# Differential attention kernel: a pair's transposes in the mix's PSUM bank, logits three steps later, joint score maxima in two slots of two banks, three single logit banks

## The chip, the core and the metric

The kernel runs on one NeuronCore of a Trainium2 chip. The metric is the device time of one execution in microseconds (us), lower is better. The profile is of one execution, by the hardware profiler.

## What is computed

The reference is a stack of four transformer-like layers, each with an attention part and a feed-forward part, over 16 sequences of 512 positions and width 256. The change touches one part of the second layer, its differential attention:

```python
q = q.reshape(B, N, H, 2, HD)      # H = 16 heads, two halves, HD = 8
k = k.reshape(B, N, H, 2, HD)
v = v.reshape(B, N, H, 2 * HD)
lam = exp(sum(lambda_q1 * lambda_k1)) - exp(sum(lambda_q2 * lambda_k2)) + LAMBDA_INIT
def sdpa(qi, ki):
    s = einsum("bnhd,bmhd->bhnm", qi, ki) * scale
    return einsum("bhnm,bmhe->bhne", softmax(s, axis=-1), v)
o = sdpa(q[..., 0, :], k[..., 0, :]) - lam * sdpa(q[..., 1, :], k[..., 1, :])
o = rms_norm(o, sub_norm_w) * (1.0 - LAMBDA_INIT)
return o @ w_proj.T + b_proj
```

B = 16, N = 512. Every head has two softmaxes, one for each half of its queries and keys, over 512 x 512 scores.

## The kernel before, in words

The whole reference is one program, stage after stage. The stage of this text is the function `phase_c1b` (L1054 on), and its tiles carry the prefix c1b in the profile. An earlier stage has split queries and keys into three bfloat16 parts; here six products of parts stand as 48 rows per half (`KROWS`), half 0 on partitions 0 to 47 and half 1 from 64, so that one matmul per half gives scores near float32.

Work is cut in **units**. A sequence has 64 of them (`UNITS`): 16 heads by 4 blocks of 128. The stage walks through **steps** s. At each step every engine does its share for that s, in the order written out by hand in one loop per engine, with semaphores between them.

- **Scores.** At step s < 1024, TensorE computes the scores of unit s, 128 queries by 512 keys, one matmul for each half (L1208). VectorE takes the maximum over the keys (L1336).
- **Groups.** After 16 units (`GSTEPS`, four heads) VectorE splits the negated maxima into three bfloat16 parts (`split_max`, L1358 to L1362). At the step with s % 16 == 1 TensorE transposes them (tile "maxima", L1216), VectorE copies them out (L1342), and one step later ScalarE issues two DMAs (L1289) that put them as three extra rows under the queries. The semaphores `max_in` tell that they landed.
- **Logits.** At step s = u + `LAG` (23 before) TensorE computes unit u once more, now with keys on partitions and with the maxima's rows (51 rows, L1248), so that the maximum is already subtracted. ScalarE takes the exponential (L1297) into the ring `pT` of 16 slots. The first unit of a group waits for `max_in`.
- **Mix.** Every two units, `mix(w)` multiplies four probabilities (two heads of a pair, two halves) with the values, on 32 columns of the array each, accumulating in bank 7 over the four key blocks of the pair (L1262). A column of ones gives the softmax's sum as well.
- **Pair.** After eight units bank 7 holds a pair of heads. ScalarE copies it to `ao` (L1312), TensorE transposes it in four pieces (tile "pair", L1222), ScalarE copies the result to `ot` (L1306).
- **End of a sequence.** Counting from `last_pair`, the step of the sequence's last pair tile: reciprocals of the sums on VectorE two steps later, GpSimd's products and squares, the mean at +12 (`SQUARES`), a square root on ScalarE with its table load at +13, further products, tile "oT" (L1227) at +19, projection tile "proj" (L1234) at +22, and the store.
- **Gathers.** SP issues 24 DMAs for the queries and keys of sequence n + 1 (L1153) when the probabilities of sequence n - 1 are done.

PSUM has eight banks. Before: banks 0 to 2 are a ring for all tiles made by `tile()` (scores of each half, maxima, pair, oT, proj), in the order of `tiles(s)`; banks 3 and 4, and 5 and 6, hold the two halves of a unit's logits, in turn; bank 7 the mix. A tile waits until the tile three before it is read: by VectorE (`tile_done`), or for a pair by ScalarE (`pair_done`).

TensorE's order in a step before: the two score halves, logits, other tiles, mix. ScalarE's: DMAs of the group, exponential, copy of the pair tile made a step ago, copy of the mix.

```python
for s in range(steps):
    for t in tiles(s)[:2]:
        tile(*t)
    u = s - LAG
    if 0 <= u < units:
        logits(u)
    for t in tiles(s)[2:]:
        tile(*t)
    if u >= 4 and (u - 4) % 2 == 0 and (u - 4) // 2 < units // 2:
        mix((u - 4) // 2)
```

Of the kernel before, what the change touches and what calls it, by code (L numbers as in the profile page):

```python
# [13 lines left out]
P = 128  # L14
B, S, DM = 16, 512, 256
Q = S // P
# [870 lines left out]
LAG = GSTEPS + 7  # L887
RING = 16
PAIR_AT, SQUARES, OT_AT, PROJ_AT = 14, 12, 19, 22
# [164 lines left out]
def phase_c1b(nc, c, d, count=B):  # L1054

    with ExitStack() as ctx:
# [23 lines left out]
        ao = ph.sb("ao", [P, 4, S])  # L1080
# [11 lines left out]
         tile_done, pair_done, logit_made, prob_made, mixed, mixed_read, rates_made, sums_read, squares_made,  # L1092
         mean_made, root_made, scale_made, scaled) = (ph.counter(n) for n in (
             "consts_in", "ones_set", "values_set", "ident_set", "lam_step", "lam_exp", "v_in", "v_ready", "stored", "max_split",
             "max_remainder", "tile_made", "tile_done", "pair_done", "logit_made", "prob_made", "mixed",
# [17 lines left out]
        def tiles(s):  # L1113

            out = [("score", s // UNITS, 2 * (s % UNITS) + half) for half in range(2) if s < units]
            if group_at(s) is not None:
                out += [("maxima", group_at(s), 0)]
            p = (s - LAG - PAIR_AT) // (2 * Q)
            if 0 <= p < pairs and s == pair_tile_step(p):
                out += [("pair", p, 0)]  # L1120
            for n in range(run):
                if s == last_pair[n] + OT_AT:
                    out += [("oT", n, 0), ("oT", n, 1)]
                if s == last_pair[n] + PROJ_AT:
                    out += [("proj", n, 0), ("proj", n, 1)]
            return out

        order = [t[0] for s in range(steps) for t in tiles(s)]
        pair_counts = [sum(k == "pair" for k in order[:i + 1]) for i in range(len(order))]

        def tiles_until(step):
            return sum(len(tiles(s)) for s in range(step + 1))

        def done_until(step):
            return sum(t[0] != "pair" for s in range(step + 1) for t in tiles(s))
# [6 lines left out]
        with nc.Block() as block:  # L1142
# [16 lines left out]
            def _(sp):  # L1159
# [14 lines left out]
                for n in range(1, run):  # L1174
                    if n >= 2:
                        sp.wait_ge(prob_made.sem, UNITS * (n - 1))
# [11 lines left out]
            def _(pe):  # L1188
                made = 0

                def tile(kind, n, k):
                    nonlocal made
                    bank, slot = made % 3, n % 2
                    if made >= 3:
                        if order[made - 3] == "pair":
                            pe.wait_ge(pair_done.sem, pair_counts[made - 3])
                        else:
                            pe.wait_ge(tile_done.sem, made - 2 - pair_counts[made - 3])
                    if kind == "score":
                        k, half = k // 2, k % 2  # L1200
# [4 lines left out]
                        elif k == 0:  # L1205
                            pe.wait_ge(qk_in[slot].sem, 16 * GATHERS * ((n + 1) // 2 if slot else n // 2))
                        rows = slice(HALF * half, HALF * half + KROWS)
                        last = nc.tensor.matmul(ps[:, bank, :], qs[rows, slot, head, m * P:(m + 1) * P],  # L1208
                                                ks[rows, slot, head, :], start=True, stop=True)
# [9 lines left out]
                    elif kind == "pair":  # L1219
                        pe.wait_ge(mixed_read.sem, n + 1)  # L1220
                        for q in range(Q):
                            last = nc.tensor.transpose(ps[:, bank, q * P:(q + 1) * P], ao[:, n % 4, q * P:(q + 1) * P], ident[:, :])  # L1222
                    elif kind == "oT":
                        pe.wait_ge(scaled.sem, 2 * (n + 1))
                        oq = oh[:, :, :].rearrange("p (q h) e -> p q (h e)", q=Q)
                        for q in range(Q):
                            last = nc.tensor.transpose(ps[:, bank, q * P:(q + 1) * P], oq[:, q, k * P:(k + 1) * P], ident[:, :])  # L1227
                    else:
# [3 lines left out]
                        for q in (2 * k, 2 * k + 1):  # L1232
                            for kk in range(KD):
                                last = nc.tensor.matmul(ps[:, bank, q % 2 * DM:(q % 2 + 1) * DM], oT[:, kk, q * P:(q + 1) * P],  # L1234
# [4 lines left out]
                def logits(u):  # L1239
# [4 lines left out]
                    if u >= 2:  # L1244
                        pe.wait_ge(prob_made.sem, u - 1)
                    for half in range(2):
                        rows = slice(HALF * half, HALF * half + KROWS + SPLIT)
                        last = nc.tensor.matmul(ps[:, 3 + 2 * (u % 2) + half, :], ks[rows, n % 2, head, m * P:(m + 1) * P],  # L1248
                                                qs[rows, n % 2, head, :], start=True, stop=True)
                    logit_made(last)  # L1250

                def mix(w):

                    m = w % Q
                    pe.wait_ge(prob_made.sem, 2 * w + 2)
                    if m == 0 and w >= Q:
                        pe.wait_ge(mixed_read.sem, w // Q)
# [8 lines left out]

                for s in range(steps):

                    for t in tiles(s)[:2]:
# [4 lines left out]
                    for t in tiles(s)[2:]:  # L1274
                        tile(*t)
                    if u >= 4 and (u - 4) % 2 == 0 and (u - 4) // 2 < units // 2:
                        mix((u - 4) // 2)

            @block.scalar
            def _(act):  # L1280
                for s in range(steps):
# [10 lines left out]
                    if 0 <= u < units:  # L1292
                        act.wait_ge(logit_made.sem, u + 1)
                        t, bank = 2 * u, 3 + 2 * (u % 2)
                        if t >= RING:
                            act.wait_ge(mixed.sem, (t - RING) // 4 + 1)
                        prob_made(nc.scalar.activation(pT[:, t % RING:t % RING + 2, :], ps[:, bank:bank + 2, :], ACT.Exp, scale=HD ** -0.5))  # L1297
                    for t in tiles(s - 1) if s else []:
# [1419 lines left out]
```

## Time and profile before

| what | us |
|---|---|
| median of 3 runs | 7250.43 (7244.36 to 7258.05) |
| profiled execution, its own time | 7258.62 |
| its span | 7257.0 |
| TensorE busy in the span | 5812.1 (80%) |
| VectorE busy | 3813.1 (53%) |
| ScalarE busy | 2709.7 (37%) |
| GpSimd busy | 1033.8 (14%) |

The span is the time from the first to the last recorded instruction. In the profile PE is TensorE's matmuls, PEld its weight loads, DVE VectorE, ACT ScalarE, POOL GpSimd, SP SyncE; ACTq and SPq are DMA-issuing instructions on those engines. A row's idle time is what the engine stood just before the instruction, and the name behind the arrow what ended it. Matmuls that run side by side, as the two halves of the scores do, count once in a busy time. The granted clock is a share of 2.4 GHz; its two levels are 1.00 and 0.50 (1.2 GHz).

### The profile page before, as it was taken

The page shows a single profiled execution, that of the slowest core. Times are in us where ns is not written, and L with a number is a line of the kernel's source. Part 1 is how long each engine was busy: PE and PEld are TensorE (multiplying, and loading weights), DVE is VectorE, ACT ScalarE, POOL GpSimd, SP SyncE. Part 2 cuts the span into 40 slices and gives each one's busy share as a digit, 9 for nine tenths or more (in the row PEclk, how much of TensorE's full clock was granted, in tenths as well). Part 3 has the DMA queues.
Part 4 walks back from the last instruction along what each step waited for, and adds up shares of the span by engine and source line. Part 5 has one row for each costly group of instructions (what it writes and reads, how often), then busy time and mean ns, then how long its engine had stood idle before and what let it go on. Part 6 is the DMA issues. An engine that isn't in the chain of part 4 may idle for free. (4 is left out here: it accounts for less than half of the span.)

```text
span 7257.0 us, 71631 instructions
## 1 busy us (share of the span) xinstructions
PE 5812.1 (80%) x24900; PEld 2952.0 (41%) x24900; DVE 3813.1 (53%) x8244; ACT 2709.7 (37%) x3560; POOL 1033.8 (14%) x720
## 2 busy tenths in 40 slices
PE   5876887777677777777876989599979968698998
PEld 3544453234112111121213444356645644355567
DVE  5776774124677767676773323255445547422221
ACT  3443443125365656565663323132223314111100
POOL 2232322024011010101010111000000000211112
PEclk8888888989788888898898999799989989899999
DMA  0000003666332232323211111000000003222245
GB/s 22 19 13 13 19 19 103 194 196 207 75 35 37 31 41 26 44 28 42 30 25 54 66 54 64 34 12 18 9 15 12 12 24 121 81 85 69 81 118 139
DMA packets 369001, 415.12 MB, mean 57 GB/s; under 512 B 25696, under 2 KB 342880, under 8 KB 368480
## 3 DMA queue, kind: packets, MB, share of 16 engines
q1 hardware_dynamic: 360608, 392.58, 22.0%
q0 software_dynamic: 6144, 16.79, 0.8%
q8 instruction: 181, 2.97, 0.2%
q10 hardware_dynamic: 1920, 1.57, 0.1%
q14 instruction: 148, 1.21, 0.1%
HBM read 289.75 MB, written 119.54 MB: 56 GB/s over the span
## 5 line engine op out<-in xcount | busy, mean ns | idle before, releaser
L1336 DVE TENSOR_REDUCE c1b_mx<-c1b_psum 128x1 f32<-128x512 f32 x2048 | 1282.8, 684 | 480.2 <-PE c1b_psum L1208 479.5
L1297 ACT ACTIVATE c1b_pT<-c1b_psum 128x1024 f32<-128x1024 f32 x1024 | 1029.1, 1025 | 729.1 <-PE c1b_psum L1248 693.0
L1208 PE MATMUL c1b_psum<-c1b_ks,c1b_qs 48*128 48x512 bf16 x2048 | 613.3, 426 | 366.8 <-ACT c1b_ot L1306 198.1
L1208 PEld LDWEIGHTS c1b_psum<-c1b_ks,c1b_qs 48*128 48x128 bf16 x2048 | 140.8, 96 | 1209.8 <-DVE c1b_mx L1336 738.7
L1262 PE MATMUL c1b_psum<-c1b_pT,c1b_v 128*32 128x512 f32 x4096 | 627.9, 683 | 0.7 <-ACT c1b_ao L1312 0.6
L1248 PE MATMUL c1b_psum<-c1b_qs,c1b_ks 51*128 51x512 bf16 x2048 | 527.4, 419 | 104.0 <-DMA c1b_qs<-c1b_mT 101.0
L2491 PE MATMUL d_psum<-d_xT,d_w 128*128 128x512 f32 x1024 | 446.2, 596 | 1.8 <-DVE d_xT L2510 1.8
L622 POOL TENSOR_TENSOR a_gm<-a_gm,a_t 128x512 f32<-128x512 f32 x240 | 323.6, 1348 | 156.9 <-DVE a_t L610 130.2
L610 DVE SCALAR_TENSOR_TENSOR a_t<-a_ex,a_bdt,a_psum 128x128 f32<-128x128 f32 x1024 | 278.7, 343 | 91.0 <-PE a_psum L588 41.8
L2518 ACT ACTIVATE d_gate<-d_psum 128x512 f32<-128x512 f32 x128 | 76.4, 597 | 628.6 <-PE d_psum L2491 628.6
L2491 PEld LDWEIGHTS d_psum<-d_xT,d_w 128*128 128x128 f32 x1024 | 196.0, 192 | 242.9 <-issue 242.2
L2529 DVE TENSOR_TENSOR d_hT<-d_gate,d_psum 128x512 f32<-128x512 f32 x128 | 87.9, 687 | 362.6 <-PE d_psum L2491 362.6
L2592 PE MATMUL e_psum<-e_eo,e_sel 128*128 128x256 f32 x1024 | 226.7, 385 | 35.3 <-DMA e_eo<-scratch_eo 35.3
L2008 PE MATMUL c_psum<-c_down,c_r 128*128 128x256 f32 x1024 | 233.5, 381 | 24.1 <-DVE c_r L1991 24.1
L1975 PE MATMUL c_psum<-c_xnT,c_up 128*128 128x512 f32 x512 | 247.7, 606 | 0.0
L1579 PE MATMUL c_psum<-c_fT,c_w 128*128 128x512 f32 x512 | 228.3, 599 | 19.9 <-DVE c_fT L1559 13.5
L2210 POOL TENSOR_TENSOR c_u<-c_u,c_u 128x512 f32<-128x512 f32 x16 | 20.2, 1265 | 1553.3 <-DVE c_u L2204 1553.3
L375 PE MATMUL a_psum<-a_xnT,a_w_in 128*128 128x512 f32 x512 | 239.0, 600 | 0.0
L1986 ACT ACTIVATE c_r<-c_psum 128x512 f32<-128x512 f32 x192 | 110.9, 592 | 314.3 <-PE c_psum L1978 271.0
L1600 PE MATMUL c_psum<-c_hT,c_w 128*128 128x512 f32 x512 | 224.7, 592 | 0.0
L2592 PEld LDWEIGHTS e_psum<-e_eo,e_sel 128*128 128x128 f32 x1024 | 198.1, 194 | 63.9 <-DMA e_eo<-scratch_eo 36.1
L2502 PE MATMUL d_psum<-d_w,d_hT 128*128 128x256 f32 x1024 | 223.7, 379 | 0.0
(396 smaller groups left out, 9689.0 us busy)
## 6 DMA issues: line engine op xcount, KB each, us to landing
b_w<-in_w SPq DMA_DIRECT2D x64, 1024.0 KB, 10.3
scratch_qk_parts<-c1a_parts SPq DMA_DIRECT2D x64, 384.0 KB, 2.6
c_x<-scratch_x SPq DMA_DIRECT2D x48, 512.0 KB, 4.0
d_w<-in_w SPq DMA_DIRECT2D x48, 512.0 KB, 6.2
c1b_qs<-scratch_qk_parts SPq DMA_DIRECT2D x180, 128.0 KB
c1b_ks<-scratch_qk_parts SPq DMA_DIRECT2D x180, 128.0 KB
c_w<-in_w SPq DMA_DIRECT2D x16, 1024.0 KB, 8.0
scratch_x<-c_x SPq DMA_DIRECT2D x32, 512.0 KB, 2.9
```

The lines of the kernel that those rows point to most:

```text
L375: last = nc.tensor.matmul(ps[:, bank, :], w_in[:, k, e * P:(e + 1) * P], xnT[:, k, :], start=k == 0, stop=k == KD - 1)
L610: last = nc.vector.scalar_tensor_tensor(t1[:, n % RT, cut], ex[:, n % RE, cut], bdt[:, q, n:n + 1], ps[:, spread[n % 2], cut], ALU.mult, A ...
L622: summed(nc.gpsimd.tensor_tensor(gm[:, :], gm[:, :], t1[:, n % RT, :], ALU.add))
L1208: last = nc.tensor.matmul(ps[:, bank, :], qs[rows, slot, head, m * P:(m + 1) * P], ks[rows, slot, head, :], start=True, stop=True)
L1248: last = nc.tensor.matmul(ps[:, 3 + 2 * (u % 2) + half, :], ks[rows, n % 2, head, m * P:(m + 1) * P], qs[rows, n % 2, head, :], start=True ...
L1262: last = nc.tensor.matmul(ps[32 * i:32 * i + 32, 7, :], v1[:, n % 2, m, head, :], pT[:, (4 * w + i) % RING, :], start=m == 0, stop=m == Q - 1,
L1297: prob_made(nc.scalar.activation(pT[:, t % RING:t % RING + 2, :], ps[:, bank:bank + 2, :], ACT.Exp, scale=HD ** -0.5))
L1336: tile_done(nc.vector.tensor_reduce(mx[:, g % 2, m, head % GH, half:half + 1], ps[:, bank, :], AX.X, ALU.max, negate=True))
L1975: last = nc.tensor.matmul(ps[:, b2 + e % 2, :], w, xnT[:, k, :], start=k == 0, stop=k == KD - 1)
L2008: last = nc.tensor.matmul(ps[:, b0 + q // 2, q % 2 * DM:(q % 2 + 1) * DM], r2[:, e, q * P:(q + 1) * P], w, start=e == 0, stop=e == N - 1)
L2491: last = nc.tensor.matmul(ps[:, bank + i % 2, :], w[:, j % 2, k, f * P:(f + 1) * P], xT[:, j % 2, k, h * 512:(h + 1) * 512], start=k == 0, ...
L2592: last = nc.tensor.matmul(ps[:, b0 + q // 2, q % 2 * DM:(q % 2 + 1) * DM], sel[:, e, q * P:(q + 1) * P], eo[:, e, :], start=e == 0, stop=e ...
```

## The change

Five things, all in `phase_c1b`:

1. The lag between scores and logits is 26 steps instead of 23, and a pair's transposes come at LAG + 11 instead of LAG + 14 (so at the same s).
2. Banks 0 to 3 are two slots of two banks for the tiles of `tile()`. A score tile is now both halves, and one VectorE instruction takes both maxima. Tile "oT" and tile "proj" are one of two banks each, with one VectorE instruction for each. A tile waits for the tile two before it.
3. Logits use banks 4, 5 and 6, one half in each in turn. Each half has its own semaphore steps and its own exponential of 512.
4. A pair's transposes go to bank 7, where its mix was, behind the copy to `ao` (2 slots instead of 4). The next pair's first mix waits for the copy out of the transposes (`pair_done`).
5. The four mixes of a pair stand at units 6, 7, 9 and 10 counted from the pair's first (before every second unit), the copy of the mix in the step of the fourth, transposes and their copy one step later.

```diff
-LAG = GSTEPS + 7
+LAG = GSTEPS + 10
-PAIR_AT, SQUARES, OT_AT, PROJ_AT = 14, 12, 19, 22
+MIX_AT, PAIR_AT, SQUARES, OT_AT, PROJ_AT = (6, 7, 9, 10), 11, 12, 19, 22
...
-            out = [("score", s // UNITS, 2 * (s % UNITS) + half) for half in range(2) if s < units]
+            out = [("score", s // UNITS, s % UNITS)] if s < units else []
...
+        def mix_at(s):
+            p, r = divmod(s - LAG - MIX_AT[0], 2 * Q)
+            return Q * p + MIX_AT.index(r + MIX_AT[0]) if 0 <= p < pairs and r + MIX_AT[0] in MIX_AT else None
...
                 def tile(kind, n, k):
-                    bank, slot = made % 3, n % 2
-                    if made >= 3:
-                        if order[made - 3] == "pair":
-                            pe.wait_ge(pair_done.sem, pair_counts[made - 3])
-                        else:
-                            pe.wait_ge(tile_done.sem, made - 2 - pair_counts[made - 3])
+                    bank, slot = 2 * (made % 2), n % 2
+                    if made >= 2:
+                        pe.wait_ge(tile_done.sem, made - 1)
...
+                        for half in range(2):
+                            rows = slice(HALF * half, HALF * half + KROWS)
+                            last = nc.tensor.matmul(ps[:, bank + half, :], qs[rows, slot, head, m * P:(m + 1) * P],
+                                                    ks[rows, slot, head, :], start=True, stop=True)
...
                 def logits(u):
-                    if u >= 2:
-                        pe.wait_ge(prob_made.sem, u - 1)
                     for half in range(2):
+                        t = 2 * u + half
+                        if t >= 3:
+                            pe.wait_ge(prob_made.sem, t - 2)
                         rows = slice(HALF * half, HALF * half + KROWS + SPLIT)
-                        last = nc.tensor.matmul(ps[:, 3 + 2 * (u % 2) + half, :], ks[rows, n % 2, head, m * P:(m + 1) * P],
-                                                qs[rows, n % 2, head, :], start=True, stop=True)
-                    logit_made(last)
+                        logit_made(nc.tensor.matmul(ps[:, 4 + t % 3, :], ks[rows, n % 2, head, m * P:(m + 1) * P],
+                                                    qs[rows, n % 2, head, :], start=True, stop=True))
                 def mix(w):
-                    pe.wait_ge(prob_made.sem, 2 * w + 2)
+                    pe.wait_ge(prob_made.sem, 4 * w + 4)
                     if m == 0 and w >= Q:
-                        pe.wait_ge(mixed_read.sem, w // Q)
+                        pe.wait_ge(pair_done.sem, w // Q)
...
+                def pair(p):
+                    pe.wait_ge(mixed_read.sem, p + 1)
+                    for q in range(Q):
+                        last = nc.tensor.transpose(ps[:, 7, q * P:(q + 1) * P], ao[:, p % 2, q * P:(q + 1) * P], ident[:, :])
+                    turned(last)
                 for s in range(steps):
-                    for t in tiles(s)[:2]:
+                    for t in tiles(s)[:1]:
                         tile(*t)
...
-                    if u >= 4 and (u - 4) % 2 == 0 and (u - 4) // 2 < units // 2:
-                        mix((u - 4) // 2)
+                    if mix_at(s) is not None:
+                        mix(mix_at(s))
+                    if pair_at(s) is not None:
+                        pair(pair_at(s))
...
             def _(act):
-                        prob_made(nc.scalar.activation(pT[:, t % RING:t % RING + 2, :], ps[:, bank:bank + 2, :], ACT.Exp, scale=HD ** -0.5))
+                        for t in (2 * u, 2 * u + 1):
+                            act.wait_ge(logit_made.sem, t + 1)
+                            if t >= RING:
+                                act.wait_ge(mixed.sem, (t - RING) // 4 + 1)
+                            prob_made(nc.scalar.activation(pT[:, t % RING, :], ps[:, 4 + t % 3, :], ACT.Exp, scale=HD ** -0.5))
+                    w, p = mix_at(s), pair_at(s)
+                    if w is not None and w % Q == Q - 1:
+                        act.wait_ge(mixed.sem, w + 1)
+                        mixed_read(nc.scalar.copy(ao[:, w // Q % 2, :], ps[:, 7, :]))
+                    if p is not None:
+                        act.wait_ge(turned.sem, p + 1)
+                        pair_done(nc.scalar.copy(
+                            ot[:, :, h:h + 2, :, :].rearrange("p q h c e -> p q (h c e)"),
+                            ps[:, 7, :].rearrange("p (q r) -> p q r", q=Q)))
...
             def _(dve):
-                        tile_done(nc.vector.tensor_reduce(mx[:, g % 2, m, head % GH, half:half + 1], ps[:, bank, :],
+                        tile_done(nc.vector.tensor_reduce(mx[:, g % 2, m, head % GH, :], ps[:, bank:bank + 2, :],
                                                           AX.X, ALU.max, negate=True))
```

## Rows read from the trace of the kernel before

**Rows 1.** The tile's view of c1b_psum: durations ns min/median/max, first and last start us

```profile
L1208 PE MATMUL c1b_psum<-c1b_ks,c1b_qs x2048: 376/387/631, 1863.6 to 3838.7; 48*128 48x512 bf16 x187
```

**Rows 2.** Busy time by engine in a stretch of the stage, granted clock, DMA share, GB/s

```profile
1910.00:3729.00 1819.00, 1407.45 (x8497) 352.19 (x8496) 1305.66 (x2282) 1098.06 (x1208) 189.69 (x99) 0.87 0.29 35
```

**Rows 3.** Groups by line, 1900 to 3850 us: busy us, mean ns, idle before and releaser

```profile
L1336 DVE TENSOR_REDUCE c1b_mx<-c1b_psum 128x1 f32<-128x512 f32 x2000 | 1253.8, 684 | 480.2 <-PE c1b_psum L1208 479.5
...
L1297 ACT ACTIVATE c1b_pT<-c1b_psum 128x1024 f32<-128x1024 f32 x1009 | 1014.6, 1024 | 728.9 <-PE c1b_psum L1248 693.0 <-DVE c1b_mx L1336 13.3 <-issue 1.0
```

**Rows 4.** Timeline: start us, us, engine, line, what, count, idle before and releaser

```profile
2625.93 0.39 PE L1208 MATMUL c1b_psum<-c1b_ks,c1b_qs 48*128 48x512 bf16 x2
...
2626.16 0.38 PE L1248 MATMUL c1b_psum<-c1b_qs,c1b_ks 51*128 51x512 bf16 x2
...
2626.35 2.48 DVE L1336 TENSOR_REDUCE c1b_mx<-c1b_psum 128x1 f32<-128x512 f32 x4 [0.22 <-PE c1b_psum L1208]
...
2627.10 0.39 PE L1208 MATMUL c1b_psum<-c1b_ks,c1b_qs 48*128 48x512 bf16 x1 [0.35 <-DVE c1b_mx L1336]
...
2627.70 0.65 PE L1222 MATMUL c1b_psum<-c_ident,c1b_ao 128*128 128x128 f32 x4
...
2628.28 1.06 PE L1262 MATMUL c1b_psum<-c1b_pT,c1b_v 128*32 128x512 f32 x8
...
2629.28 0.39 PE L1208 MATMUL c1b_psum<-c1b_ks,c1b_qs 48*128 48x512 bf16 x2
...
2630.85 0.58 ACT L1306 COPY c1b_ot<-c1b_psum 128x512 f32<-128x512 f32 x1
...
2631.48 0.39 PE L1208 MATMUL c1b_psum<-c1b_ks,c1b_qs 48*128 48x512 bf16 x2 [1.60 <-ACT c1b_ot L1306]
```

**Rows 5.** Waits, 1900 to 3850 us: us in total, times, longest

```profile
PE c1b_psum L1208 <- ACT c1b_ot L1306: 198.1, 124, 1.6
...
PE c1b_psum L1248 <- DMA c1b_qs<-c1b_mT: 101.0, 16, 9.3
```

**Rows 6.** Timeline of TensorE: three successive starts of a pair's transposes

```profile
2214.79 0.66 PE L1222 MATMUL c1b_psum<-c_ident,c1b_ao 128*128 128x128 f32 x4
...
2227.30 0.66 PE L1222 MATMUL c1b_psum<-c_ident,c1b_ao 128*128 128x128 f32 x4
...
2240.59 0.66 PE L1222 MATMUL c1b_psum<-c_ident,c1b_ao 128*128 128x128 f32 x4
```

**Rows 7.** Timeline: issue of the second group's maxima on ScalarE, and TensorE's logits behind

```profile
2164.32 1.50 ACTq L1289 DMA_DIRECT2D c1b_qs<-c1b_mT  x2
...
2179.70 0.61 PE L1248 MATMUL c1b_psum<-c1b_qs,c1b_ks 51*128 51x512 bf16 x2 [6.85 <-DMA c1b_qs<-c1b_mT]
```

**Rows 8.** Windows: one at the low and one at the full granted clock

```profile
2174.60:2188.10 13.50, 8.40 (x33) 1.33 (x34) 4.94 (x8) 4.35 (x5) 0.00 (x0) 0.50 0.72 77
...
2205.50:2270.00 64.50, 50.81 (x348) 14.20 (x348) 51.10 (x89) 43.19 (x48) 0.00 (x0) 1.00 0.03 10
```

**Rows 9.** Groups by line and form: a 1024-wide read of PSUM on VectorE

```profile
L858 DVE TENSOR_TENSOR b_hb<-b_psum,b_w1b 16x1024 f32<-16x1024 f32 x32 | 38.8, 1211 | 130.4 <-PE b_psum L817 130.4
```

**Rows 10.** Timeline of ScalarE: a group's two DMA issues and four exponentials

```profile
2610.96 1.81 ACTq L1289 DMA_DIRECT2D c1b_qs<-c1b_mT  x2
...
2612.88 3.77 ACT L1297 ACTIVATE c1b_pT<-c1b_psum 128x1024 f32<-128x1024 f32 x4 [1.48 <-PE c1b_psum L1248]
```

**Rows 11.** Timeline of VectorE: start of the maxima's splitting, and the next reductions

```profile
2607.37 0.18 DVE L1358 CAST c1b_mparts<-c1b_mx 128x32 bf16<-128x32 f32 x1
...
2608.14 2.48 DVE L1336 TENSOR_REDUCE c1b_mx<-c1b_psum 128x1 f32<-128x512 f32 x4
```

**Rows 12.** Timeline of TensorE at the low clock: mix, scores, logits

```profile
2184.46 1.94 PE L1262 MATMUL c1b_psum<-c1b_pT,c1b_v 128*32 128x512 f32 x8
...
2186.33 0.61 PE L1208 MATMUL c1b_psum<-c1b_ks,c1b_qs 48*128 48x512 bf16 x2
...
2186.73 0.64 PE L1248 MATMUL c1b_psum<-c1b_qs,c1b_ks 51*128 51x512 bf16 x2
```

More of the change, by code:

```diff
@@ L1113, in tiles, with done_until, pair_at @@
         def tiles(s):
-            out = [("score", s // UNITS, 2 * (s % UNITS) + half) for half in range(2) if s < units]
+            out = [("score", s // UNITS, s % UNITS)] if s < units else []
             if group_at(s) is not None:
                 out += [("maxima", group_at(s), 0)]
-            p = (s - LAG - PAIR_AT) // (2 * Q)
-            if 0 <= p < pairs and s == pair_tile_step(p):
-                out += [("pair", p, 0)]
             for n in range(run):
                 if s == last_pair[n] + OT_AT:
-                    out += [("oT", n, 0), ("oT", n, 1)]
+                    out += [("oT", n, 0)]
                 if s == last_pair[n] + PROJ_AT:
-                    out += [("proj", n, 0), ("proj", n, 1)]
+                    out += [("proj", n, 0)]
             return out
-        order = [t[0] for s in range(steps) for t in tiles(s)]
-        pair_counts = [sum(k == "pair" for k in order[:i + 1]) for i in range(len(order))]
-        def tiles_until(step):
+        def done_until(step):
             return sum(len(tiles(s)) for s in range(step + 1))
-        def done_until(step):
-            return sum(t[0] != "pair" for s in range(step + 1) for t in tiles(s))
+        def pair_at(s):
+            p = (s - LAG - PAIR_AT) // (2 * Q)
+            return p if 0 <= p < pairs and s == pair_tile_step(p) else None
+        def mix_at(s):
+            p, r = divmod(s - LAG - MIX_AT[0], 2 * Q)
+            return Q * p + MIX_AT.index(r + MIX_AT[0]) if 0 <= p < pairs and r + MIX_AT[0] in MIX_AT else None
         def unit(u):
@@ L1225, in tile @@
                         oq = oh[:, :, :].rearrange("p (q h) e -> p q (h e)", q=Q)
-                        for q in range(Q):
-                            last = nc.tensor.transpose(ps[:, bank, q * P:(q + 1) * P], oq[:, q, k * P:(k + 1) * P], ident[:, :])
+                        for kk in range(KD):
+                            for q in range(Q):
+                                last = nc.tensor.transpose(ps[:, bank + kk, q * P:(q + 1) * P], oq[:, q, kk * P:(kk + 1) * P], ident[:, :])
                     else:
@@ L1231, in tile @@
                         pe.wait_ge(tile_done.sem, done_until(last_pair[n] + OT_AT))
-                        for q in (2 * k, 2 * k + 1):
+                        for q in range(Q):
                             for kk in range(KD):
-                                last = nc.tensor.matmul(ps[:, bank, q % 2 * DM:(q % 2 + 1) * DM], oT[:, kk, q * P:(q + 1) * P],
+                                last = nc.tensor.matmul(ps[:, bank + q // 2, q % 2 * DM:(q % 2 + 1) * DM], oT[:, kk, q * P:(q + 1) * P],
                                                         w_proj[:, kk, :], start=kk == 0, stop=kk == KD - 1)
@@ L1292, in _ @@
                     if 0 <= u < units:
[L1293 to L1296, printed above, removed]
-                        prob_made(nc.scalar.activation(pT[:, t % RING:t % RING + 2, :], ps[:, bank:bank + 2, :], ACT.Exp, scale=HD ** -0.5))
-                    for t in tiles(s - 1) if s else []:
-                        if t[0] == "pair":
-                            p = t[1]
-                            at = tiles_until(s - 2) + [k[0] for k in tiles(s - 1)].index("pair")
-                            act.wait_ge(tile_made.sem, at + 1)
-                            n, h = p // (HEADS // 2), 2 * (p % (HEADS // 2))
-                            if n and h == 0:
-                                act.wait_ge(sums_read.sem, 2 * n)
-                            pair_done(nc.scalar.copy(
-                                ot[:, :, h:h + 2, :, :].rearrange("p q h c e -> p q (h c e)"),
-                                ps[:, at % 3, :].rearrange("p (q r) -> p q r", q=Q)))
```

41 lines of the change are left out of this document (15 added, 26 removed).

## The prediction

> **What bounds the kernel now.** I first took the share of the span that the change can touch. The differential attention stage (tiles c1b) writes its first score tile at 1863.6 us and its last at 3838.7 [rows 1]: 1975.1 us for 16 sequences, 123.4 us each of 64 units (a unit is one head's block of 128 queries, both halves). In its middle no engine is full: of 1819 us TensorE is busy 1407, VectorE 1306, ScalarE 1098 [rows 2]. So waits between engines set the pace, and the groups by line say where: VectorE's maximum sits idle 480 us for TensorE's scores, ScalarE's exponential 693 us for TensorE's logits [rows 3].
>
> Then the order of time. In two ordinary units [rows 4] TensorE issues both score matmuls (2625.93), 0.23 us later both logits, and VectorE starts 0.42 us after the scores' start. It reduces four halves in 2.48 us and then idles 0.22; TensorE waits 0.35 us for a bank before the fourth half. The two units take 3.35 us (to 2629.28), with 1.00 for the mix and 0.58 for a pair's transposes in it, against 2.48 of VectorE's work. Every eight units the pair comes: its tile takes one of the three score banks, ScalarE copies it out only behind the next unit's exponential (ends 2631.43), and TensorE stands 1.60 us (2631.48). That wait sums to 198 us over 124 pairs [rows 5]. The starts of the pairs' transposes give the whole rhythm: 12.5 us from 2214.79 to 2227.30, 13.3 to 2240.59, the latter with a group's maxima; these two values return through the stage wherever nothing special falls in [rows 6]. A sequence has four of each, 103.2 us; the other 20.2 of its 123.4 are special events: one wait of some 6.85 us for the DMA that brings the maxima while the next sequence is gathered [rows 5, 7], TensorE at 1.2 GHz behind it [rows 8], the square root's tables, the output transposes and projection.
>
> **The change, part by part, in the time of one block of eight units.**
>
> *Joint maxima.* 16 reductions become 8 of twice the width. Back to back the single ones stand (2.48 - 0.68)/3 = 0.60 us apart [rows 4]. A 1024-wide read of PSUM on VectorE takes 1.21 [rows 9], 0.53 more than 0.68, so the joint ones should stand 0.60 + 0.53 = 1.13 apart: 9.05 us a block for 9.6. The bounds are 1.07 (fixed part wholly hidden) and 1.21 (nothing overlapped). The Trainium skill, page "VectorE: DVE Perf Modes", section "The DRAIN you can't avoid", says the next operation starts only when the pipeline is empty; by that the joint ones stand 1.21 apart, 0.64 us more a block and 80 us in all. The reductions at 0.60 for a duration of 0.68 contradict it, so 1.13 stays.
>
> *Two slots of two banks.* TensorE needs unit s-2 reduced before it writes unit s. A slot comes free 1.21 + 0.07 after a reduction starts, the next scores are readable 0.42 later, 1.70 in all, and VectorE has 2.26 us of work in two slots: 0.56 us of slack. The halves' matmuls always start together again (they did so only when both banks were free), and the 0.35 wait has no place.
>
> *Pair in the mix's bank.* It leaves the score rotation, and the 1.60 us stand goes: 198 us over the stage if nothing takes its place. The new queue in bank 7 is mix 4, copy out, transposes, copy out, next mix. The copy starts when the last mix ends; the scores and logits of the next unit (0.45) lie over its 0.58, so the transposes are late by some 0.2. The next mix is three units later and finds the bank free. Both ScalarE copies stay (2 x 0.5). The mixes move from every second unit to offsets 6, 7, 9, 10: two come in adjacent units.
>
> *Single logit banks.* One exponential of 1024 becomes two of 512. Four wide ones take 3.77, so 0.92 apart, of duration 1.02 [rows 10]; a 512-wide copy takes 0.58 [rows 4], so 0.92 - 0.44 = 0.48 apart: ScalarE 16 x 0.48 + 1.0 = 8.7 us a block for 8.3. Bounds: 0.43 (no fixed part) and 0.58. What is queued behind the new waits: the second half's logits now wait for the first exponential of the unit before, with the mix and the next scores behind them on TensorE.
>
> *Sum for a block without a group.* TensorE: plain unit 0.45, unit with mix 0.45 + 1.00, pair unit 0.45 + 0.58: 3 x 0.45 + 4 x 1.45 + 1.03 = 8.2. VectorE 9.05, ScalarE 8.7: VectorE is the bound, narrowly. Two mixes in a row (2.9) overrun two reductions (2.26) by 0.64, more than the 0.56 of slack. I worked the eight units through with the handovers (0.42 from a matmul's start to its reader, 0.07 from a reader's end to the writer). The first mix couple costs nothing. Between the couples ScalarE, nearly full, finishes the exponential that the second logits wait for some 0.5 us late, ahead of a mix: VectorE then idles 0.23 behind the first mix of the second couple, 0.30 behind the second, 0.30 behind the pair's transposes. 9.05 + 0.83 = 9.9 us for 12.5.
>
> *Block with a group.* VectorE adds 0.77 of splitting [rows 11] and some 0.4 for the copy of the turned maxima, which before lay in its idle time. The maxima tile must now wait until the unit just ahead is reduced, with a mix behind it. ScalarE then issues the two DMAs, 1.81 us [rows 10], ahead of its exponentials; the second logits behind wait for them, and a mix and the next scores behind those. Worked from the start of the last reduction of the group: splitting to 2.0 us, the next unit reduced at 3.2, maxima turned from 3.3, mix to 4.5, copy of the maxima to 4.7, DMAs to 6.5, first exponential to 7.2, logits and mix to 8.5, scores readable at 8.9, where VectorE has been done since 7.2: 1.7 idle. 9.9 + 1.2 + 1.7 = 12.8 us for 13.3. Nearly all of the gain is lost here; this is my least certain term.
>
> *Logits three steps later.* The 30-packet transfer issued at 2164.32 lets TensorE go on at 2179.70, 15.4 us later, and TensorE arrived at 2172.85 [rows 7]. The need moves from 5 to 8 steps behind the issue, but steps are shorter: about 11.4 us of cover for 8.5, so 4.0 us of wait for 6.85, 2.8 less. The gathers of SP, released by the last exponential of the sequence before, move by the same three steps and stay in front of the same transfer, so I leave its 15.4. The number of steps stays 1076 (the lag grows by 3, the pair comes 3 earlier), but three fewer units have scores and logits side by side: about 1.13 + 1.1 apart for 1.42 together, 2.4 us, and 26 narrow exponential couples at the end bring 1.6: +4 us once.
>
> *Joint oT and projection tiles* have the same matmuls, and one VectorE instruction for two: nothing. The buffer ao with 2 slots for 4: its reader is 1 unit behind, nothing.
>
> Per sequence: 4 x 9.9 + 4 x 12.8 + (20.2 - 2.8) = 108.2 for 123.4. Sixteen of them save 243, less 4: 239. Against the profiled execution (7257.0 span, 7258.6 its time) that is 7019.6; the median of the runs is 8.2 lower, so I say 7011.
>
> **The rivals.**
>
> *Near the VectorE limit.* If the handovers overlap better than my worked schedule, blocks come at 9.2 and 11.0 us, and special events shrink to 16: 4 x 9.2 + 4 x 11.0 + 16 = 96.8 a sequence, 422 us less, 6828. For: the limit is 9.05 and queues absorb jitter. Against: 0.56 us of slack.
>
> *ScalarE becomes the bound.* If each of the four mixes exposes a handover (0.42 + 0.07) on top of 8.7, blocks are 10.7 and 13.6 (0.8 over mine), and special events stay 20: 117.2, 95 us less, 7155. For: its 8.7 against 9.05 leaves little to make up for 1.8 of DMA issue and the table loads. Against: ScalarE waited 729 us before [rows 3], and a unit's logits run one unit ahead.
>
> *The clock, and slower.* At 1.2 GHz a mix takes 1.87 us instead of 1.00 (2184.46 to 2186.33), and scores 0.40 instead of 0.23 (to 2186.73) [rows 12], logits alike, so TensorE alone needs 3 x 0.80 + 4 x 2.67 + 0.80 + 1.16 = 15.0 us a block, some 16.5 with half the surplus of a group, where I count 11.35 in the mean. Before, TensorE had slack for this; now each block at the low clock costs 5.15. The mechanism: the DMA wait of the second group drops the clock as now, and with TensorE as the bound behind it short waits keep it down. It decides from three more blocks of a sequence's eight at the low clock, (123.4 - 108.2)/5.15 = 2.95; with four more a sequence takes 128.8, and the time is 5.4 x 16 + 4 = 90 us above the median, 7340. The Trainium skill, page "TensorE: Matmul & The Clock Gate", section "A second HAM failure mode: psum-queue depth-cycling", names such short idling between matmul groups while PSUM banks are cycled as a cause of an oscillating clock. Against: from 2205.5 to 2270 TensorE has the ordinary short waits and the granted clock is 1.00; it is 0.50 right behind the DMA wait [rows 8].
>
> *No change.* The pair's wait could come back whole as the wait for the copy out of bank 7 (1.60 again) and the DMA's wait stay as it is: 4 x 11.5 + 4 x 14.4 + 20.2 = 123.8, 10 us more in all, 7260. The 0.45 of matmuls over 0.58 of copy speaks against.
>
> **How the numbers follow.** Forecast 0.60, near the limit 0.14, ScalarE bound 0.17, no change or nearly 0.03, clock 0.06. Faster by over 0.2% (14.5 us, about what a measurement of this kernel can tell from no change): 0.91; within it 0.03; slower 0.06. The forecast's own bounds: joint reductions at 1.07 or 1.21, group blocks at 11.5 or 14 (4 x 1.2 x 16 = 77 us either way), more or less low clock (3 us a sequence, 48). Extended into the two faster and smaller cases, 8 in 10 lie between 6865 and 7140.
>
> **What the next profile would show.** Right: 8 units of 9.9 and 12.8 us between transposes of pairs; reductions of 128x1024 near 1.21 us, 1.13 apart; no wait of scores for the pair's copy; the wait for the maxima's DMA near 4 us; ScalarE's exponentials near 0.59; busy share of VectorE up from 72% of the stage. Wrong: transposes waiting over 0.5 us for the copy of the mix, logits waiting for exponentials in every unit, group blocks under 11 or over 14, or a granted clock in the stage below 0.8 (0.87 now [rows 2]).

## The result, and the profile after

The changed kernel takes 7016.95 us in the median of four runs (7013.31 to 7022.71), the kernel before 7249.27 beside it: a ratio of 0.9679, 95% interval 0.9662 to 0.9696. The forecast was 7011. The total is right within 6 us, but two of its terms are off by 3.4 and 3.6 us a sequence, in opposite directions, and VectorE, which the forecast names as the bound of a block, is not what sets the pace of the plain blocks (those without a group).

The tile's view of c1b_psum and the busy times in a stretch of the stage, to set beside [rows 1] and [rows 2]:

```profile
L1204 PE MATMUL c1b_psum<-c1b_ks,c1b_qs x2048: 376/386/632, 1861.8 to 3586.3; 48*128 48x512 bf16 x187
```

```profile
1910.00:3580.00 1670.00, 1396.09 (x8962) 393.34 (x8961) 1306.01 (x1394) 1177.39 (x2259) 202.50 (x105) 0.94 0.31 39
```

From the first score tile to the last it is 1724.5 us, 107.8 a sequence, for 123.4; the forecast said 108.2. VectorE is busy 78% of the stretch (72% before), TensorE 84% (77%), and the granted clock is 0.94 for 0.87. The groups by line, 1900 to 3640 us, to set beside [rows 3]:

```profile
L1331 DVE TENSOR_REDUCE c1b_mx<-c1b_psum 128x2 f32<-128x1024 f32 x997 | 1185.5, 1219 | 233.7 <-PE c1b_psum L1204 217.3
L1298 ACT ACTIVATE c1b_pT<-c1b_psum 128x512 f32<-128x512 f32 x2045 | 1073.3, 616 | 480.8 <-PE c1b_psum L1242 318.3 <-DVE c1b_mx L1331 162.0
```

VectorE's idle time ahead of the maxima is halved (480 before). ScalarE's 162 us behind line 1331 are the groups' DMA issues, which wait for the maxima and stand ahead of its exponentials. Now one plain block of eight units in TensorE's timeline, to set beside [rows 4]:

```profile
2209.62 0.66 PE L1263 MATMUL c1b_psum<-c_ident,c1b_ao 128*128 128x128 f32 x4 [0.17 <-ACT c1b_ao L1302]
2210.21 0.39 PE L1204 MATMUL c1b_psum<-c1b_ks,c1b_qs 48*128 48x512 bf16 x2
2210.44 0.38 PE L1242 MATMUL c1b_psum<-c1b_qs,c1b_ks 51*128 51x512 bf16 x2
2210.66 0.38 PE L1204 MATMUL c1b_psum<-c1b_ks,c1b_qs 48*128 48x512 bf16 x2
2210.88 0.38 PE L1242 MATMUL c1b_psum<-c1b_qs,c1b_ks 51*128 51x512 bf16 x1
2211.61 0.39 PE L1242 MATMUL c1b_psum<-c1b_qs,c1b_ks 51*128 51x512 bf16 x1 [0.36 <-ACT c1b_pT L1298]
2211.93 0.39 PE L1204 MATMUL c1b_psum<-c1b_ks,c1b_qs 48*128 48x512 bf16 x2
2212.15 0.83 PE L1242 MATMUL c1b_psum<-c1b_qs,c1b_ks 51*128 51x512 bf16 x2
2212.91 1.06 PE L1255 MATMUL c1b_psum<-c1b_pT,c1b_v 128*32 128x512 f32 x8
2213.91 0.39 PE L1204 MATMUL c1b_psum<-c1b_ks,c1b_qs 48*128 48x512 bf16 x2
...
2215.44 0.39 PE L1204 MATMUL c1b_psum<-c1b_ks,c1b_qs 48*128 48x512 bf16 x2
...
2215.89 0.38 PE L1204 MATMUL c1b_psum<-c1b_ks,c1b_qs 48*128 48x512 bf16 x2
...
2218.05 0.39 PE L1204 MATMUL c1b_psum<-c1b_ks,c1b_qs 48*128 48x512 bf16 x2
...
2219.58 0.39 PE L1204 MATMUL c1b_psum<-c1b_ks,c1b_qs 48*128 48x512 bf16 x2
...
2220.36 0.66 PE L1263 MATMUL c1b_psum<-c_ident,c1b_ao 128*128 128x128 f32 x4 [0.17 <-ACT c1b_ao L1302]
2220.95 0.39 PE L1204 MATMUL c1b_psum<-c1b_ks,c1b_qs 48*128 48x512 bf16 x2
```

The 1.60 us stand behind a pair is gone, and so are the 0.35 us in every second unit: no wait for a score slot is left. From scores to scores the eight units take 0.45, 1.27, 1.98, 1.53, 0.45, 2.16, 1.53 and 1.37 us, 10.74 in all; the block is 10.74 us (2209.62 to 2220.36) where the forecast said 9.9. Without a wait a plain unit takes 0.45, one with a mix 1.53 and the pair's 1.37: 8.84 in all. The other 1.90 us lie in three units (0.82, 0.45 and 0.63), and in each of them the second half of the logits is issued apart from the first: it waits for an exponential. The two halves at 2212.15 are printed as one row, whose 0.83 us for 0.38 shows the gap. What ended some of TensorE's waits, 1900 to 3640 us, to set beside [rows 5]:

```profile
PE c1b_psum L1242 <- ACT c1b_pT L1298: 163.2, 255, 2.0
...
PE c1b_psum L1242 <- DMA c1b_qs<-c1b_mT: 39.2, 14, 4.1
...
PE c1b_psum L1263 <- ACT c1b_ao L1302: 19.6, 110, 0.7
```

The transposes wait 0.17 us for the copy of the mix, as forecast (0.2). A block with a group's event, in ScalarE's timeline, to set beside [rows 10]; here the reciprocals of a sequence's end fall in as well:

```profile
2228.38 1.49 ACTq L1290 DMA_DIRECT2D c1b_qs<-c1b_mT  x2
2229.97 2.06 ACT L1298 ACTIVATE c1b_pT<-c1b_psum 128x512 f32<-128x512 f32 x4 [3.61 <-DVE c1b_mx L1331]
```

and what it does to TensorE and VectorE:

```profile
2230.63 0.39 PE L1242 MATMUL c1b_psum<-c1b_qs,c1b_ks 51*128 51x512 bf16 x1 [1.45 <-ACT c1b_pT L1298]
2230.94 1.07 PE L1255 MATMUL c1b_psum<-c1b_pT,c1b_v 128*32 128x512 f32 x8
...
2243.74 0.61 PE L1242 MATMUL c1b_psum<-c1b_qs,c1b_ks 51*128 51x512 bf16 x2 [3.28 <-DMA c1b_qs<-c1b_mT]
```

```profile
2225.68 2.35 DVE L1331 TENSOR_REDUCE c1b_mx<-c1b_psum 128x2 f32<-128x1024 f32 x2
...
2232.37 1.23 DVE L1331 TENSOR_REDUCE c1b_mx<-c1b_psum 128x2 f32<-128x1024 f32 x1 [1.45 <-PE c1b_psum L1204]
```

This is the chain that the forecast worked out: DMA issue, exponentials late, the second logits 1.45 us late, a mix behind them, VectorE idle 1.45 us (forecast 1.7). The transfer issued at 2228.38 lets the logits go on at 2243.74, 15.4 us later as before [rows 7], and TensorE waited 3.28 of it. Two joint reductions in 2.35 us with a duration of 1.22 stand 1.13 apart. The Trainium skill, page "VectorE: DVE Perf Modes", section "The DRAIN you can't avoid", says that the next operation does not start until the pipeline is empty, except that one that is not held starts earlier. A full wait would be 1.22 apart; these two are 1.13 apart, which fits the exception that the forecast left out. The block from 2282.68 to 2295.45, 12.77 us, is one with a group alone (its two ends are starts of a pair's transposes, to set beside [rows 6]; between them its two longest waits):

```profile
2282.68 0.66 PE L1263 MATMUL c1b_psum<-c_ident,c1b_ao 128*128 128x128 f32 x4 [0.17 <-ACT c1b_ao L1302]
...
2288.13 0.34 PE L1212 MATMUL c1b_psum<-c1b_identb,c1b_mparts 128*24 128x128 bf16 x3 [0.56 <-DVE c1b_mx L1331]
...
2291.83 0.39 PE L1242 MATMUL c1b_psum<-c1b_qs,c1b_ks 51*128 51x512 bf16 x1 [1.48 <-ACT c1b_pT L1298]
...
2295.45 0.66 PE L1263 MATMUL c1b_psum<-c_ident,c1b_ao 128*128 128x128 f32 x4 [0.17 <-ACT c1b_ao L1302]
```

Four of 10.74 and four of 12.77 make 94.0 us; in the forecast's way of counting the special events hold the other 13.8 of 107.8.

### The profile page after: what moved, and what is told of

The parts are those of the page before. It is cut to its first block and busy times, and to the rows that moved or that the text cites. A ratio compares the mean times of both kernels' runs of the same rounds, so it can differ in the third digit from the quotient of the medians.

```text
span 7011.7 us, 72438 instructions
## 1 busy us (share of the span) xinstructions
PE 5721.8 (82%) x24900; PEld 2971.7 (42%) x24900; DVE 3738.0 (53%) x7188; ACT 2730.9 (39%) x4584; POOL 1035.0 (15%) x720
## 5 line engine op out<-in xcount | busy, mean ns | idle before, releaser
L1331 DVE TENSOR_REDUCE c1b_mx<-c1b_psum 128x2 f32<-128x1024 f32 x1024 | 1216.3, 1219 | 234.1 <-PE c1b_psum L1204 217.6
L1298 ACT ACTIVATE c1b_pT<-c1b_psum 128x512 f32<-128x512 f32 x2048 | 1074.8, 616 | 488.8 <-PE c1b_psum L1242 326.4
L1242 PE MATMUL c1b_psum<-c1b_qs,c1b_ks 51*128 51x512 bf16 x2048 | 565.3, 398 | 212.3 <-ACT c1b_pT L1298 163.2
L1255 PE MATMUL c1b_psum<-c1b_pT,c1b_v 128*32 128x512 f32 x4096 | 584.0, 640 | 0.0
L1204 PE MATMUL c1b_psum<-c1b_ks,c1b_qs 48*128 48x512 bf16 x2048 | 419.2, 405 | 37.9 <-DMA c1b_ks<-scratch_qk_parts 21.5
L1204 PEld LDWEIGHTS c1b_psum<-c1b_ks,c1b_qs 48*128 48x128 bf16 x2048 | 99.3, 94 | 593.2 <-issue 294.5
L1242 PEld LDWEIGHTS c1b_psum<-c1b_qs,c1b_ks 51*128 51x128 bf16 x2048 | 138.6, 96 | 444.3 <-ACT c1b_pT L1298 371.0
```

The costliest lines, as they stand in the source:

```text
L1204: last = nc.tensor.matmul(ps[:, bank + half, :], qs[rows, slot, head, m * P:(m + 1) * P], ks[rows, slot, head, :], start=True, stop=True)
L1242: logit_made(nc.tensor.matmul(ps[:, 4 + t % 3, :], ks[rows, n % 2, head, m * P:(m + 1) * P], qs[rows, n % 2, head, :], start=True, stop=True))
L1255: last = nc.tensor.matmul(ps[32 * i:32 * i + 32, 7, :], v1[:, n % 2, m, head, :], pT[:, (4 * w + i) % RING, :], start=m == 0, stop=m == Q - 1,
L1298: prob_made(nc.scalar.activation(pT[:, t % RING, :], ps[:, 4 + t % 3, :], ACT.Exp, scale=HD ** -0.5))
L1331: tile_done(nc.vector.tensor_reduce(mx[:, g % 2, m, head % GH, :], ps[:, bank:bank + 2, :], AX.X, ALU.max, negate=True))
```

## The experiments

Each ratio is against the kernel before, run beside the experiment; the changed kernel's own was 0.9679, 0.9662 to 0.9696.

**The lag alone.**

```diff
-LAG = GSTEPS + 7
+LAG = GSTEPS + 10
```

> The kernel before with the lag alone raised from 23 to 26. If the wait for the maxima's DMA is simply covered by three more steps (3 x 1.65 us), it falls from 6.85 to about 2 us in 15 sequences: 73 us less, and with it part of the low clock behind the wait, some 2 to 3 us a sequence, 40 us: 7140 us. Rival: the low clock comes from TensorE's density and not from this wait, and only the wait goes: 7176 us. Rival two: the wait comes back as another (tables, output transposes): above 7220 us.

Measured: 7206.07 us, ratio 0.9939 (0.9920 to 0.9959), 35 us under the median of before (0.6% by the ratio), half or less of the 74 us that the first rival gave to the wait alone. The waits of this kernel, 1900 to 3640 us:

```profile
PE c1b_psum L1208 <- ACT c1b_ot L1306: 91.0, 57, 1.6
PE c1b_psum L1216 <- ACT c1b_ot L1306: 89.0, 56, 1.6
...
PE c1b_psum L1248 <- DMA c1b_qs<-c1b_mT: 26.6, 15, 4.5
```

The DMA's wait fell from 101 to 26.6 us as reckoned. But three steps later every second pair's tile stands three places ahead of a group's maxima tile, which needs its bank: half of the pair's waits now stand in front of line 1216, so the maxima come late too, and blocks with a group take 14.5 to 14.8 us for 13.3. The time lies between the two rivals, 7176 and 7220: part of the gain came back as another wait, through the place of the steps and not their number.

**The pair moved, old rings kept** (lag 26, the mixes at units 6, 7, 9 and 10, three single score banks, single maxima, exponentials of 1024).

```diff
-                        if order[made - 3] == "pair":
-                            pe.wait_ge(pair_done.sem, pair_counts[made - 3])
-                        else:
-                            pe.wait_ge(tile_done.sem, made - 2 - pair_counts[made - 3])
+                        pe.wait_ge(tile_done.sem, made - 2)
...
-                        pe.wait_ge(mixed_read.sem, w // Q)
+                        pe.wait_ge(pair_done.sem, w // Q)
...
+                def pair(p):
+                    pe.wait_ge(mixed_read.sem, p + 1)
+                    for q in range(Q):
+                        last = nc.tensor.transpose(ps[:, 7, q * P:(q + 1) * P], ao[:, p % 4, q * P:(q + 1) * P], ident[:, :])
+                    turned(last)
```

> The kernel before with lag 26 and with the pair's transposes in the mix's bank and the mixes at units 6, 7, 9 and 10, but the three single score banks, the single maxima and the wide exponentials kept. If the pair's wait carries the gain: 1.6 us in 128 pairs, 205 us, beside the lag's part: blocks of about 10.9 and 12.5 us and a time near 6980 to 7020 us, so that joint maxima and single logit banks bring nothing or cost a little. Rival: two slots of two banks carry a good part; then blocks stay near 11.7 and the time at 7070 us or above.

Measured: 6988.41 us, ratio 0.9640 (0.9604 to 0.9676): the lowest median of the study. Against the lag alone that is 218 us, where the pair's wait had been 205. The 218 are not the wait alone: the run moves the mixes too, and the granted clock of 1910 to 3530 us is 0.94 for 0.90. In a plain block, all of it at 1.00, the step from 12.50 to 11.04 is 1.46 us for the wait of 1.60. Three starts of a pair's transposes, TensorE's timeline, and its waits for a score bank:

```profile
2205.09 0.66 PE L1262 MATMUL c1b_psum<-c_ident,c1b_ao 128*128 128x128 f32 x4 [0.17 <-ACT c1b_ao L1301]
2217.20 0.66 PE L1262 MATMUL c1b_psum<-c_ident,c1b_ao 128*128 128x128 f32 x4 [0.38 <-ACT c1b_ao L1301]
2228.24 0.66 PE L1262 MATMUL c1b_psum<-c_ident,c1b_ao 128*128 128x128 f32 x4 [0.17 <-ACT c1b_ao L1301]
```

```profile
PE c1b_psum L1204 <- DVE c1b_mx L1331: 143.4, 410, 2.1
```

Blocks take 12.1 us with a group and 11.04 without, for 12.77 and 10.74 in the changed kernel. So joint maxima and single logit banks gain 0.3 us in a plain block and lose 0.7 in one with a group: together they bring nothing, and rather cost. The whole-kernel intervals of the two overlap, so a cost of up to 0.4% is seen in the blocks but not proved by these times; the run with narrow exponentials below comes back to it.

**The lag taken back in the changed kernel.**

```diff
-LAG = GSTEPS + 10
+LAG = GSTEPS + 7
```

> The changed kernel with its lag put back to 23. Three steps of 1.35 us less cover: the wait for the maxima's DMA grows by 4 us in 15 sequences, 60 us, and the low clock behind it costs a part of what the old one did, 0 to 3 us a sequence: 7080 to 7120 us. Rival: the lag bought nothing beside the other parts (TensorE would wait for ScalarE instead): below 7040 us.

Measured: 7177.36 us, ratio 0.9902 (0.9866 to 0.9939), 160 us worse than with 26, far outside both expectations. Its waits and the stretch 1910 to 3530 us, with the same stretch of the changed kernel below:

```profile
PE c1b_psum L1242 <- ACT c1b_pT L1298: 105.7, 258, 1.0
PE c1b_psum L1242 <- DMA c1b_qs<-c1b_mT: 73.9, 16, 7.8
```

```profile
1910.00:3530.00 1620.00, 1368.05 (x8051) 346.90 (x8049) 1216.56 (x1255) 1065.61 (x2034) 177.50 (x92) 0.86 0.30 37
```

```profile
1910.00:3530.00 1620.00, 1354.01 (x8705) 379.89 (x8704) 1267.58 (x1351) 1144.35 (x2197) 190.04 (x99) 0.94 0.32 40
```

The DMA's wait grew by 35 us only (39.2 in the changed kernel), the maxima tile's wait for VectorE (L1212) by 27, from 43.0 to 69.7. The clock fell to 0.86: 0.28 of the stretch at 1.2 GHz for 0.12, some 260 us more. That left two readings, the missing cover or the place of the mixes against the groups' steps.

**Two instructions for a slot's maxima.**

```diff
-                        tile_done(nc.vector.tensor_reduce(mx[:, g % 2, m, head % GH, :], ps[:, bank:bank + 2, :],
+                        nc.vector.tensor_reduce(mx[:, g % 2, m, head % GH, 0:1], ps[:, bank, :], AX.X, ALU.max, negate=True)
+                        tile_done(nc.vector.tensor_reduce(mx[:, g % 2, m, head % GH, 1:2], ps[:, bank + 1, :],
```

> The changed kernel with its two-bank score slots kept, but each slot reduced by two instructions of 512 instead of one of 1024. They take 1.20 us for 1.13. If VectorE bounds the blocks, 0.07 us x 1024 = 72 us: 7089 us. Rival: TensorE and ScalarE bound them (plain blocks of 10.7 us against 9.05 of VectorE's work), and VectorE's slack hides most of it: 7017 to 7035 us.

Measured: 7022.95 us, ratio 0.9690 (0.9652 to 0.9728): no difference. Two starts of a pair's transposes in it:

```profile
2268.45 0.66 PE L1263 MATMUL c1b_psum<-c_ident,c1b_ao 128*128 128x128 f32 x4 [0.17 <-ACT c1b_ao L1302]
2279.19 0.66 PE L1263 MATMUL c1b_psum<-c_ident,c1b_ao 128*128 128x128 f32 x4 [0.17 <-ACT c1b_ao L1302]
```

The plain block is 10.74 us again, to the hundredth, with 0.5 us more work on VectorE. VectorE does not bound it: the rival held, and the forecast's reading of the block falls. A block with a group alone took 13.0 us for 12.77, so there VectorE still counts, but for less than its added work.

**Lag 31 in the changed kernel**, the place of 23 with eight more steps of cover (`LAG = GSTEPS + 15`).

> The changed kernel with lag 31, eight more than 23: full cover for the DMA, but mixes and pairs against the groups' steps as with lag 23. Theory of the place: lag 23 lost 160 us mostly because a mix stands in another place against the maxima's steps, which starves engines and drops the clock; then the DMA's wait (74 us there) and a little clock come back, and it stays near 7080 us, 60 or more above lag 26. Rival, theory of the cover: all of the 160 was the DMA's wait and the clock behind it: below 7000 us.

Measured: 7012.72 us, ratio 0.9663 (0.9647 to 0.9679). With the same place and no DMA wait left, it is 165 us under lag 23, which is all of the loss, and 13 us above the rival's 7000. So my theory of the place falls as an account of the time. The clock is 0.91 in the stretch, between 0.86 and 0.94:

```profile
1910.00:3530.00 1620.00, 1429.06 (x8812) 380.09 (x8812) 1296.34 (x1374) 1161.97 (x2223) 197.96 (x103) 0.91 0.32 40
```

The blocks show more than the total. With lag 23 and 31 a group's maxima tile falls at the end of one block and its DMA issues at the start of the next. At the full clock the two take 11.5 and 11.9 us, together no more than the changed kernel's 10.74 and 12.77. But most of the second ones take 13.0 to 14.8 us, part of them at 1.2 GHz, with no wait for a DMA in them. One such block of lag 31 in TensorE's and ScalarE's timelines, then the same block at the low clock and, in a later sequence, at the full one:

```profile
2178.26 1.50 ACTq L1290 DMA_DIRECT2D c1b_qs<-c1b_mT  x2
...
2180.51 0.39 PE L1242 MATMUL c1b_psum<-c1b_qs,c1b_ks 51*128 51x512 bf16 x1 [0.50 <-ACT c1b_pT L1298]
...
2181.97 0.60 PE L1242 MATMUL c1b_psum<-c1b_qs,c1b_ks 51*128 51x512 bf16 x1 [0.59 <-ACT c1b_pT L1298]
...
2183.49 1.93 PE L1255 MATMUL c1b_psum<-c1b_pT,c1b_v 128*32 128x512 f32 x8
```

```profile
2178.81:2193.22 14.41, 12.90 (x68) 2.56 (x68) 9.68 (x9) 9.33 (x19) 0.00 (x0) 0.76 0.01 3
...
2613.46:2625.37 11.91, 10.29 (x68) 2.40 (x68) 9.69 (x9) 9.33 (x19) 0.00 (x0) 1.00 0.01 2
```

TensorE waits 0.50 and 0.59 us for exponentials behind the DMA issues, and its next mix takes 1.93 us, the time at the low clock. So the place does cost, by the mechanism that I had in mind: 75.4 us for 71.7 with lag 26 in six blocks of one sequence. Lag 31 has that back in the sequence's other two blocks (33.8 us for 37.6), and lag 23 does not (38.8). Cover decides between 23 and 31, but how much of the 160 us is the wait, and how much the clock behind it, no run separates.

**Lag 34 in the changed kernel**, the place of 26 (`LAG = GSTEPS + 18`).

> The changed kernel with lag 34, eight more than 26, so that every mix and pair stands in the same place against the groups' steps and only the cover for the maxima's DMA grows, by 8 x 1.35 = 11 us. If cover alone is the matter, the wait of 39 us in all goes and some of the low clock behind it: 6950 to 6985 us. Rival: gathers start eight units later and run into the next sequence's first scores or the next group's transfer: 7010 us or above.

Measured: 7006.21 us, ratio 0.9648 (0.9631 to 0.9665), 11 us under lag 26 by the medians (the intervals of the ratios just touch), in the gap between the two expectations. The wait for the maxima's DMA is gone from the list of waits; this stands there instead:

```profile
PE c1b_psum L1204 <- DMA c1b_ks<-scratch_qk_parts: 13.1, 7, 3.4
```

The gathers, eight units later, now reach into the next sequence's first scores, as the rival had it, and the clock of the stretch is 0.92 for 0.94 in the profile, which is of the slowest of the four runs. With 26 the cover was nearly enough.

**Narrow exponentials on the old rings**, the pair moved, four logit banks (the diff is that of `logits` and of the exponential in the change, with `3 + t % 4` for the bank and a wait for `t - 3`).

> The old rings with the pair moved and lag 26 (6988 us), and on top two narrow exponentials for a wide one, each half of the logits with its own semaphore, over the same four banks. If the fixed part of the second exponential is what the single logit banks cost, 0.06 us x 1024, as far as ScalarE is full: 10 to 40 us slower, near 7010 us. Rival: the narrow ones cost nothing or start earlier (below 6990 us), and what the changed kernel loses against the old rings is the missing fourth logit bank or the score slots.

Measured: 6999.88 us, ratio 0.9641 (0.9625 to 0.9658), the same ratio as with wide ones. The expected 10 to 40 us are not to be seen in it. What differs from the changed kernel is now only the banks: four logit banks for three, and three single score banks with single maxima for two slots. Its wait for exponentials, 1900 to 3640 us, is this, for 163.2 in the changed kernel:

```profile
PE c1b_psum L1241 <- ACT c1b_pT L1297: 1.8, 3, 0.6
```

So the wait of the second logits does not come of the narrow exponentials. The missing fourth logit bank is its likely cause; but here the scores wait 127.7 us for VectorE, which gives ScalarE time as well, and plain blocks take 11.04 again. The interval 0.9625 to 0.9658 lies below the changed kernel's 0.9662 to 0.9696: here the times too say that the new banks cost a little, some 0.4%. Which of the two sets of banks costs it stays open.

**Lag 34 on the old rings, the pair moved.**

> The old rings with the pair moved, and lag 34 for 26. Its wait for the maxima's DMA sums to 52 us; if it goes with part of the low clock: 6920 to 6950 us, the fastest so far. Rival as for the changed kernel with lag 34: collision of the later gathers, 6985 us or above.

Measured: 6997.12 us, ratio 0.9646 (0.9626 to 0.9667), no better than with 26. TensorE's wait for the gathers is longer here than in the changed kernel with lag 34:

```profile
PE c1b_psum L1204 <- DMA c1b_ks<-scratch_qk_parts: 23.5, 9, 5.5
```

## Why the prediction came out, and where it failed

*The pair's wait* was sized right: 1.60 us in 128 pairs, with 19.6 us for the copy of the mix in its place. With the pair and the mixes moved on top of the lag, the old banks reach 6988 us: these parts are the whole result, and the new banks add nothing to it.

*Blocks with a group*: 12.8 us forecast, 12.77 measured, and the late second logits in the trace are those worked out. But the figure is in part luck: the forecast was 9.9 and 2.9 for the group, measured are 10.74 and 2.03. TensorE's order gives the 2.03: 0.81 around the maxima tile, and 1.85 for 0.63 in front of the second logits.

*Plain blocks* are the step that failed: 9.9 forecast, 10.74 measured, 3.4 us a sequence or 54 in all. Two things were wrong. A unit with a mix takes TensorE 1.53 us and the pair's unit 1.37, not 1.45 and 1.03, since 0.1 us passes between logits and mix and the transposes wait 0.17: 8.84 for 8.2. And I took VectorE for the bound, with 0.83 us of its idle time; it is TensorE with its wait for ScalarE, 1.90 us a block and 163 us in 255 waits of the second logits. The two-instruction run shows that more work on VectorE leaves the plain block as it is, and the run with four logit banks that narrow exponentials do not bring this wait by themselves; that three banks bring it is likely but not shown alone. The rival "ScalarE becomes the bound" gives 10.7 us for the plain block, but that is luck for the most part: it adds a handover at each of four mixes to 8.7 us of ScalarE's work, and the trace has three waits, one of them in a unit without a mix, on 8.84 us of TensorE's. Its group blocks (13.6) and special events (20) were too high.

*Special events*: 17.4 us forecast, 13.8 measured. The DMA's wait shrank to 2.8 us (39.2 in 14) for 4.0; before it was 6.3 in the mean (101.0 in 16), not the 6.85 of one sequence. The rest, 2.4 us, I put down to the clock, which no run separates: from the granted 0.87 and 0.94, 473 us of the stretch were at 1.2 GHz before and 200 after, and I had kept the low clock as it was. The lag alone brings 0.90 and the moved pair on top of it 0.94; with the lag taken back in the changed kernel the clock is 0.86 and the time 160 us longer. This miss, 3.6 us a sequence, cancels that of the plain blocks; that the total came within 6 us owes as much to that as to the sum.

*Once*: from the last score tile to the end of the span it is 3425.4 us for 3418.3, 7.1 more where 4 was forecast; how much of that is the stage's end is not shown.

*Joint maxima* stand 1.13 us apart as forecast, but gain nothing in a plain block, since VectorE is not what TensorE waits for there. *The clock rival* did not come in the changed kernel, where a mean of 0.94 was granted. What it is about, short idling of TensorE while banks are cycled (the Trainium skill, page "TensorE: Matmul & The Clock Gate", section "A second HAM failure mode: psum-queue depth-cycling"), is to be seen in part in the same kernel with lag 31: its clock fell behind waits of 0.50 and 0.59 us, with no wait for a DMA near, though not in every sequence. The plain block shown of the changed kernel has waits of 0.36 and 0.25 us and ran at 1.00.

Left open: what makes the clock fall in the blocks behind a group with lag 23 and 31, why lag 34 loses some clock although its wait is gone, whether three logit banks or two score slots cost more, and whether spreading the mixes or moving the copy of the transposes from ScalarE to VectorE would shorten the plain block. None of these was tried by itself.

## What to carry to other kernels

A tile that a slow second reader empties should not stand in a ring that a fast one shares: taking it out, with the mixes moved and a longer lag, gave over 3%, and widening the ring's slots nothing more. When one wait is removed, ask which handover is next, not which engine has most work; VectorE with eight reductions 1.13 us apart (9.0) and ScalarE with the forecast's 8.7 of 10.74 us are both short of it, while TensorE waits for the handover of a logit bank. And a change of lag moves work in two ways, by its length and by its place against periodic steps: try it inside the final version, for alone it showed 35 us and in the changed kernel 160, and look at the blocks as well as the total.

## What the runs showed of the hardware

TensorE's granted clock fell not only behind waits of several us for a DMA. With lag 31, where no such wait is left, it fell to the low level behind two waits of 0.50 and 0.59 us, and the block of 14.41 us had a mean of 0.76. In a later sequence the block with the same two waits took 11.91 us at 1.00, so what decides it stays open. Lag 23 against 26 has 35 us more of the DMA's wait, 0.16 more of the stretch at 1.2 GHz and 160 us more time; part of that low clock lies in blocks like the one of lag 31, so the 160 us are not the price of that wait alone.

And a small transfer (30 packets) behind a running gather took 15.4 us from issue to use in the sequence shown of both kernels. From the second sequence on it took 13.2 to 15.7 us before and 14.3 to 16.2 after, though the engines' pace differs more.
